# Two-layer graph network on one core: earlier table loads and scaling on ScalarE, doubled columns and one bank per tile for the table's products, node pieces of VectorE in another order

**Trace summary.** How to read it: one execution, slowest core, us unless ns; L and a number is a source line. 1 busy time by engine, 2 the same in 40 slices (tenths; PEclk the granted TensorE clock), 3 DMA queues, 4 the chain that set the end, 5 groups by cost and what they waited for, 6 DMA issues and landing times.

```text
span 4189.0 us, 99099 instructions
## 1 busy us (share of the span) xinstructions
PE 3710.4 (89%) x24040; PEld 3016.8 (72%) x24040; DVE 3467.6 (83%) x12532; ACT 670.2 (16%) x1319; POOL 3115.1 (74%) x3250
## 2 busy tenths in 40 slices
PE   6888898988989999898978888988888898889888
PEld 5676676766767777676767777777777777777776
DVE  5888888888888888888868888888888888888887
ACT  1011111111121111111111111111111111111111
POOL 4777777777777777777757777777777777777776
PEclk9999999999999999999989999999999999999998
DMA  4333333333333333333322333333333333333322
GB/s 118 75 81 83 82 82 82 82 83 82 82 82 82 82 82 83 82 81 81 82 65 73 76 74 76 75 76 76 74 76 76 76 76 75 76 77 74 76 74 67
DMA packets 471037, 330.12 MB, mean 79 GB/s; under 512 B 300929, under 2 KB 412864, under 8 KB 470972
## 3 DMA queue, kind: packets, MB, share of 16 engines
q0 software_dynamic: 155488, 265.53, 24.5%
q1 hardware_dynamic: 314188, 63.60, 7.6%
q10 hardware_dynamic: 1296, 0.24, 0.0%
HBM read 312.94 MB, written 16.06 MB: 79 GB/s over the span
## 4 chain that ended last, share of the span: by engine, by line
POOL 24%; issue 15%; DVE 5%; DMA 3%; PE 3%; DVEq 1%; POOLq 0%; SPq 0%; ACT 0%; ACTq 0%
POOL rows L486 24%; DMA rows<-table,src 3%; DVE sh_dot L771 1%; PE bank L1140 1%; DVE hot L760 1%; DVE prod L802 1%; DVE prod L798 1%; DVEq L832 1%; PE bank L1122 1%; PE bank L1105 1%; DVE prod L806 1%; PE bank L1142 1%; DVE sh_vec L766 0%; DVE acc L826 0%; DVE acc L819 0%
## 5 line engine op out<-in xcount | busy, mean ns | idle before, releaser
L486 POOL DMA_INDIRECT rows<-table,src x3224 | 3083.4, 956 | 1054.3 <-issue 924.5
L1140 PE MATMUL bank<-hot,prod 128*128 128x96 f32 x6448 | 1414.8, 302 | 429.3 <-DVE acc L826 386.8
L1140 PEld LDWEIGHTS bank<-hot,prod 128*128 128x128 f32 x6448 | 1028.1, 198 | 653.4 <-issue 429.4
L1142 PE MATMUL bank<-hot,prod 128*128 128x48 f32 x6448 | 1154.6, 262 | 0.0
L1142 PEld LDWEIGHTS bank<-hot,prod 128*128 128x128 f32 x6448 | 1020.8, 200 | 0.0
L555 ACT ACTIVATE hidden<-bank 128x256 f32<-128x256 f32 (+1 forms) x806 | 395.6, 491 | 2979.5 <-PE bank L1105 2978.8
L1105 PE MATMUL bank<-attr,fc1w 128*128 128x256 f32 (+1 forms) x1612 | 778.4, 567 | 3.2 <-ACT hidden L555 2.5
L766 DVE TENSOR_TENSOR sh_vec<-rows,sph 128x384 f32<-128x384 f32 x806 | 449.7, 558 | 379.0 <-DMA rows<-table,src 371.8
L798 DVE TENSOR_TENSOR prod<-bank,rows 128x256 f32<-128x256 f32 x1612 | 674.5, 418 | 99.5 <-PE bank L1122 5.2
L1122 PEld LDWEIGHTS bank<-fc2w,hidden 100*128 100x128 f32 x3224 | 590.8, 203 | 230.0 <-issue 212.7
L1118 PE MATMUL bank<-fc2w,hidden 128*128 128x384 f32 x1612 | 632.4, 518 | 0.0
(11 more groups left out here) (106 smaller groups left out, 1628.8 us busy)
## 6 DMA issues: line engine op xcount, KB each, us to landing
rows<-table,src POOLq DMA_INDIRECT x3224
attr<-in_attr SPq DMA_DIRECT2D x403, 32.0 KB
src<-in_src SPq DMA_DIRECT2D x806, 2.0 KB
sph<-in_sph SPq DMA_DIRECT2D x806, 8.0 KB
attr<-in_attr SPq DMA_DIRECT2D x403, 20.0 KB
x_in_t<-in_xt SPq DMA_DIRECT2D x49, 96.0 KB, 2.5
x_in<-in_x SPq DMA_DIRECT2D x49, 80.0 KB, 2.5
table<-maps SPq DMA_DIRECT2D x49, 80.0 KB, 2.2
```

Source lines behind the costliest of these rows:

```text
L486: return nc.gpsimd.indirect_dma_start(out=rows[:, k, t, :], out_offset=None, in_=d[f"table{l}"][0:NT * P, :], in_offset=bass.IndirectOffse ...
L1140: mm(ps[:, 0:AB_COLS], p[:, 0:C_AT], o[:, 0:SPH, :].rearrange("p b w -> p (b w)"), start=(t == 0), stop=last, skip_group_check=True)
L1142: done = mm(ps[:, AB_COLS:COUNT_COLS], p[:, C_AT:PROD], o[:, 0:SPH + 1:SPH, :], start=False, stop=last, skip_group_check=True)
```

**Starting point.**

| what | value |
|---|---|
| time, median of 3 runs | 4183.54 us (4182.41 to 4185.05) |
| profiled execution: its own time, and its span | 4190.84 us, 4189.0 us |
| busy share of the span: PE, PEld, DVE, POOL, ACT | 89%, 72%, 83%, 74%, 16% |
| first gather of layer 0, first gather of layer 1 | 78.37 us, 2143.67 us after the span's start |
| idle time of GpSimd before those two | 45.9 us, 27.0 us |
| DMA engines between 40 and 60 us | 80% busy, 216 GB/s |
| mean duration of a weight load of the table's products | 333 ns |

**Reference program.**

```python
f0, f1 = x0 @ Wl1_0 * a * inv8, einsum('num,uv->nvm', x1, Wl1_1) * a * inv32   # per node: the table
h = silu(edge_scalars @ Wfc1)                     # per edge, 16 -> 64
w0, w1, w2, w3 = split(h @ Wfc2)                  # 192 columns
e0, e1 = f0[edge_src], f1[edge_src]               # gather of 160 floats per edge
mid0, mid1 = w0 * e0 * sh0, w3 * einsum('eum,em->eu', e1, sh1) / sqrt(3)
mid2, mid3 = w1[:, :, None] * e0[:, :, None] * sh1, w2[:, :, None] * e1 * sh0
n0..n3 = segment_sum(mid0..mid3, edge_dst) / count
conv = node products of n0..n3; alpha = [n0, n1] @ Wa
x = layernorm(x + sc + alpha * conv)              # sc: x times Wsc0, Wsc1
```

**Patch.**

- SP queues the four loads of layer 0's table weight right behind the first quad (before, ScalarE queued them); ScalarE queues node_a and the destination indices; GpSimd zeroes acc before it queues its weight loads.
- ScalarE scales the table weight; VectorE did.
- TensorE begins with WARM = 2 matmuls of zeros with 512 columns. In the table's products each column of the weight is given twice, and each tile has a PSUM bank of its own (before, two tiles shared one); a product waits for the pair four before it (before, eight).
- VectorE takes a pair's tiles out of PSUM by one operation each; index preparation starts after five of its pairs (before, two); the scaling of the other weights stands between pairs.
- The count of edges outside the window moves from the start to between the layers, on VectorE and TensorE.
- VectorE's step is put in another order: sums and the window's one-hot come first, then the node pieces, all in one place ahead of the operation that waits for the gathered rows; the node pieces are spread over later steps (STATS 8, ROOT and NORM 9, TRANS 10).

```diff
 BEHIND = 3
+WARM = 2

...
     assert head + BODY * n_bodies <= base[NT - 2] + 4
-    LOAD, STAGE, CONV, GATE, MIX, ROOT, RECIP, NORM = 4, 4, 5, 5, 6, 7, 7, 8
-    TRANS, COPY, MAPS, OUT, RESID, CLEAR = 9, 10, 11, 12, 12, 13
-    STORE = (17, 13)
+    LOAD, STAGE, CONV, BASE, GATE, MIX, STATS, ROOT, NORM = 4, 4, 5, 5, 6, 7, 8, 9, 9
+    TRANS, COPY, MAPS, OUT, RESID, CLEAR = 10, 11, 11, 12, 12, 13
+    STORE = (17, 14)
     ADDED = BODY * BEHIND - 1
...

-            for q in range(min(QUAD_SLOTS, n_quads)):
+            load_quad(0)
+            sp.wait_ge(nodew_zeroed, 1)
+            for dst, source in table_loads:
+                sp.dma_start(dst, source).then_inc(nodew_in, 16)
+            for q in range(1, min(QUAD_SLOTS, n_quads)):
                 load_quad(q)
...
             nc.gpsimd.iota(row_i[:, :], pattern=[[1, P]], base=0, channel_multiplier=-1).then_inc(iota_made, 1)
+            nc.gpsimd.memset(acc[:, :, :], 0.0).then_inc(acc_zeroed, 1)
             nc.gpsimd.iota(bound_i[:, :, :], pattern=[[P, -(-n_bounds // BODY)], [0, BODY]], base=0,
                            channel_multiplier=0).then_inc(iota_made, 1)
-            pool.dma_start(dst_i[:, :], d["dst"]).then_inc(index_in, 16)
-            pool.dma_start(first_i[:, :], d["first"].partition_broadcast(P)).then_inc(index_in, 16)
             pool.wait_ge(weights_zeroed, 7)
             for dst, source in pool_loads:
                 pool.dma_start(dst, source).then_inc(more_weights_in, 16)
-            nc.gpsimd.memset(acc[:, :, :], 0.0).then_inc(acc_zeroed, 1)

...
         def _(act):
-            act.wait_ge(nodew_zeroed, 1)
-            for dst, source in table_loads:
-                act.dma_start(dst, source).then_inc(nodew_in, 16)
             act.dma_start(node_a[:, :], d["node_a"]).then_inc(node_a_in, 16)
+            act.dma_start(dst_i[:, :], d["dst"]).then_inc(index_in, 16)
+            act.dma_start(first_i[:, :], d["first"].partition_broadcast(P)).then_inc(index_in, 16)
+            act.wait_ge(zeros_made, 1)
+            nc.scalar.copy(std[:, 0:1], zeros[:, 0:1])
             act.wait_ge(weights_zeroed, 7)
             todo = list(act_loads)

             def weight_in():
                 dst, source = todo.pop(0)
                 act.dma_start(dst, source).then_inc(weights_in, 16)
+            act.wait_ge(nodew_in, 16 * len(table_loads))
+            nc.scalar.activation(nodew[0][:, 0, 0:MUL0], nodew[0][:, 0, 0:MUL0], ACT.Copy, scale=1.0 / math.sqrt(MUL0))
+            nc.scalar.activation(nodew[0][:, 0, MUL0:FEAT], nodew[0][:, 0, MUL0:FEAT], ACT.Copy,
+                                 scale=1.0 / math.sqrt(MUL1)).then_inc(nodew_ready, 1)
             for _ in range(4):
...
                 for i in range(pair_tiles(q, j)):
-                    done = nc.scalar.activation(rows[:, q % RING, 2 * j + i, :], bank[p % 8][:, i * FEAT:(i + 1) * FEAT],
+                    done = nc.scalar.activation(rows[:, q % RING, 2 * j + i, :], bank[(2 * p + i) % 8][:, 0:FEAT],
                                                 ACT.Copy, scale=node_a[:, 4 * q + 2 * j + i:4 * q + 2 * j + i + 1])
...
                                                1.0 / math.sqrt(MUL1), None, ALU.mult)
-            dve.wait_ge(nodew_in, 16 * len(table_loads))
-            scale_nodew(0, 0).then_inc(nodew_ready, 1)
             nc.vector.memset(x_in_t[:, :, :, :], 0.0)
             nc.vector.memset(x_t[:, :, :, :], 0.0)
             for l in range(2):
                 nc.vector.memset(convyz[l][:, :, :], 0.0)
-            nc.vector.memset(zeros[:, :], 0.0)
             nc.vector.memset(eps[:, :], LN_EPS)
...
                         dve.wait_ge(table0_stored[q % RING], 16 * (q // RING))
-                    nc.vector.tensor_tensor(
-                        rows[:, q % RING, 0:n_t, :],
-                        bank[p % 8][:, 0:n_t * FEAT].rearrange("p (t f) -> p t f", t=n_t),
-                        node_a[:, 4 * q:4 * q + n_t].unsqueeze(2).broadcast_to([P, n_t, FEAT]),
-                        ALU.mult).then_inc(pair_dve, 1)
+                    for i in range(n_t):
+                        done = nc.vector.tensor_tensor(
+                            rows[:, q % RING, i, :], bank[(2 * p + i) % 8][:, 0:FEAT],
+                            node_a[:, 4 * q + i:4 * q + i + 1].broadcast_to([P, FEAT]), ALU.mult)
+                    done.then_inc(pair_dve, 1)
             mine = [(p, q) for p, (q, j) in enumerate(pairs) if j == 0]

             dst_by_chunk = "p (c t) -> p c t"
-            table_pairs(2)
+            table_pairs(5)
             dve.wait_ge(iota_made, 3)
+            dve.wait_ge(index_in, 32)
             nc.vector.tensor_copy(iota[:, :], iota_i[:, :])
-            own(nc.vector.tensor_scalar(ident[:, :], row_i[:, :], 0.0, None, ALU.is_equal))
-            dve.wait_ge(index_in, 32)
             own(nc.vector.tensor_copy(first_f[:, :], first_i[:, :]))
...
             table_pairs(1)
-            own(nc.vector.tensor_scalar(inside[:, :], dst_rel[:, :], float(WIN), None, ALU.is_lt))
...
-            nc.vector.tensor_tensor(n_inside[:, :], n_inside[:, :], n_late[:, :], ALU.subtract).then_inc(counted, 1)
-            table_pairs(2)
             dve.wait_ge(weights_in, 16 * len(act_loads))
             dve.wait_ge(more_weights_in, 16 * len(pool_loads))
             third = 1.0 / math.sqrt(VEC)
             scale_nodew(0, 1)
             scale_nodew(1, 0)
             own(scale_nodew(1, 1))
+            table_pairs(1)
+            own(nc.vector.tensor_scalar(ident[:, :], row_i[:, :], 0.0, None, ALU.is_equal))
             for l in range(2):
...
             table_pairs(len(mine))
-            dve.wait_ge(total_done, 1)
-            nc.vector.tensor_scalar(n_outside[:, :], bank[7][0:1, 0:1], -1.0, float(n_slots),
-                                    ALU.mult, ALU.add).then_inc(outside_ready, 1)
+
+            def count_outside():
+
...
+                nc.vector.tensor_tensor(n_inside[:, :], n_inside[:, :], n_late[:, :],
+                                        ALU.subtract).then_inc(counted, 1)
+                dve.wait_ge(total_done, 1)
+                nc.vector.tensor_scalar(n_outside[:, :], bank[1][0:1, 0:1], -1.0, float(n_slots),
+                                        ALU.mult, ALU.add).then_inc(outside_ready, 1)

...
                 def step(c, k, tile):
+                    if in_range(c - 3, C):
+                        add_sums(l, c - 3, k - 3)
+                    if in_range(c, C):
+                        windows(l, c, k)
                     if l == 0 and tile(RESID) is not None:
                         resid(tile(RESID))
                     if tile(NORM) is not None:
+                        invert_std(l, tile(NORM))
                         norm(l, tile(NORM))
+                    if tile(STATS) is not None:
+                        stats_in(l, tile(STATS))
+                        aggregate(l, tile(STATS))
                     if tile(MIX) is not None:
                         mix_in(l, tile(MIX))
-                    if in_range(c - 3, C):
-                        add_sums(l, c - 3, k - 3)
-                    if tile(MIX) is not None:
-                        stats_in(l, tile(MIX))
-                    if tile(GATE) is not None:
-                        gate_first(l, tile(GATE))
+                    if l == 0 and tile(GATE) is not None:
+                        invert_count(tile(GATE))
+                        scale_by_a(tile(GATE))
+                        gate_in(tile(GATE))
+                    if l == 0 and tile(BASE) is not None:
+                        base_in(tile(BASE))
                     if in_range(c, C):
-                        windows(l, c, k)
-                    if tile(MIX) is not None:
-                        aggregate(l, tile(MIX))
-                    if l == 0 and tile(GATE) is not None:
-                        gate_second(tile(GATE))
-                    if in_range(c, C):
+                        spreads(l, c, k)
                         products(l, c, k, 0)
-                    if l == 0 and tile(GATE) is not None:
-                        gate_third(tile(GATE))
-                    if in_range(c, C):
                         products(l, c, k, 1)
-                    if l == 0 and tile(GATE) is not None:
-                        gate_last(tile(GATE))
-                    if tile(RECIP) is not None:
-                        invert_std(l, tile(RECIP))
                 over_steps(dve, step, base[NT - 1] + (RESID if l == 0 else NORM))
                 if l == 0:
+                    count_outside()
                     dve.wait_ge(acc_cleared, NT)
...
             mm = nc.tensor.matmul
+            pe.wait_ge(zeros_made, 1)
+            for _ in range(WARM):
+                mm(bank[7][:, :], zeros[:, :], zeros[:, :].unsqueeze(1).broadcast_to([P, 4, P]), start=True, stop=True)
             pe.wait_ge(nodew_ready, 1)
             K = VEC * MUL1
             for p, (q, j) in enumerate(pairs):
                 if j == 0:
```

(64 more changed lines are left out.)

**After the run.** The kernel now needs 0.86% less time.

The changed kernel takes 4147.97 us (median of four runs, 4145.17 to 4149.46) against 4183.18 us for the kernel before (its median with a fourth run; 4183.54 above is of three): 35.2 us less, ratio 0.9914 with a 95% interval of 0.9897 to 0.9932. The profiled execution took 4145.17 us with a span of 4143.4 us.

What follows compares the result with a forecast made beforehand. GpSimd's gathers pace both layers (about 1.26 us x 3224 = 4060 us), so the change acts only outside them. Terms: -23 (start) - 7 (tiles) + 1 (late weights) + 1.5 (between layers) = about -28, to 4155 us, range 4143 to 4177.

Steps and rivals of the forecast that it cites:

- The table's first product was to come 23 us earlier: At the start: scaling on ScalarE and earlier loads bring the first product from 32.67 to about 9.5 us, 23 us earlier.
- The table was to be made 7 us faster: Table's products at the start: about 0.70 us per tile instead of 0.85, so 49 tiles gain about 7 us.
- 1 us lost to weights that land late: At the start: VectorE's wait for late weights loses 1 us.
- 0.70 us per tile: Table's products: estimated time per tile, from about 0.65 for products and 2.7 us of transfers per four tiles.
- my terms gave 29: Start terms: first product 23 us earlier, tiles 7 us faster, 1 us lost to late weights.
- doubled columns bring TensorE's full clock: Table's products: if warm-up and doubled columns fail at this, 0.55 us more per tile, 27 us, about 4190 us; slower: 0.05.
- the reordered node pieces stay in VectorE's slack: VectorE's step in the layers: the new order of node pieces fits in its slack; no term in the sum.
- 956 ns as the price of a gather: GpSimd in both layers: 3,224 gathers of 956 ns each, 0.3 us apart, their number unchanged.
- Between the layers 1 to 2 us were to be lost: Between the layers: last tile's convolution stands behind the previous tile's norm, 1 to 2 us lost.
- The count of edges that was moved there: Between the layers: the moved count overlaps layer 1's first gathers; no term in the sum.

**Why the prediction was right, and where it was not.**

The forecast was 28 us less than before, 4155 us, with 4143 to 4177 us as range; 4147.97 us was measured, 35.2 us less. The main cause is the earlier start: the first gather came at 51.19 instead of 78.37 us, and with the old order of VectorE's step put back and all else of the change kept, the kernel took 26.8 us less than before. The rest came from the new order of VectorE's step, which the forecast had put at nothing: alone, in the kernel before, it gave 8.3 us.

- The table's first product was to come 23 us earlier: right. It moved from 32.67 to 9.41 us, 23.3 us, because ScalarE scales the table's weight in 0.26 us beside GpSimd's memset of the accumulator, where VectorE had needed 20.69 us. With VectorE scaling again in the changed kernel the first product came at 22.30 us, just after the memset's end: 12.9 us are the choice of the engine, and the rest VectorE too would have got, since the memset now starts at 1.14 instead of 11.47 us. The Trainium skill, page "SBUF — State Buffer", section "Who interferes with whom", says that a VectorE operation in a two-port mode, which a scaling by a constant can take, and a GpSimd operation block each other for the whole instruction, while ScalarE waits for neither; the traces agree (20.69 and 11.83 us on VectorE, both ending with the memset, 0.26 on ScalarE).
- The table was to be made 7 us faster, with 1 us lost to weights that land late: the direction was right, the size off. From first product to last take-out the stage went from 42.5 us (32.67 to 75.17) to 38.3 (9.41 to 47.68), 4.2 us. I had 0.70 us per tile throughout, and it was 0.78; the clock was 0.50 for about the first 5 us and again for 6.9 us. The late weights made VectorE wait 8.1 us, not 1, since GpSimd queues its share of them only behind its memset, from 22.7 us on; but with that wait moved behind the table the first gather came only 0.5 to 1.5 us sooner, since transfers then kept the DMA engines 98% busy. At the first gather 27.2 us were gained; my terms gave 29.
- That doubled columns bring TensorE's full clock was the assumption whose failing would have led to 4190 us: it held. With single columns the granted clock stayed at 0.50 for all 42 us; with doubled ones it rose about 5 us after the first product. The two warm-up matmuls did not carry the full clock to the products: it was 0.50 when the first product ran, 4.6 us after them. No run left them out.
- That the reordered node pieces stay in VectorE's slack, and so give nothing, is the step that failed. VectorE's slack was right, but VectorE's work is not free for GpSimd: an operation with two SBUF inputs holds up a gather that starts just behind it, and gathers set the pace. I read 956 ns as the price of a gather, where 946 is the price and the rest was waiting. In the kernel before, all 138 gathers that started 0.05 to 0.35 us behind the start of such an operation took over 1.0 us; with the new order alone 77 started there. With those two VectorE operations replaced by memsets the gathers of over 1.0 us fell from 181 to 26, and layer 0 from 2037.3 to 2016.8 us (the whole kernel got no faster by it, since 44 stops of 4.3 us came in layer 1). The same section of the Trainium skill's page says that a VectorE instruction with two SBUF inputs contends with a GpSimd instruction that reads SBUF; the runs agree (a gather reads its row numbers there, and 181 were long with these operations, 26 without). How the gain divides between the layers is not settled: in single profiles layer 1 varied by as much with the old order (2025.6 and 2017.8 us).
- Between the layers 1 to 2 us were to be lost, since the last tile's convolution now stands behind the previous tile's norm: it was 0.6 us. From the last gather of layer 0 to the first of layer 1 it went from 27.96 to 28.53 us. The count of edges that was moved there cost no gather a wait: it ran from 3.3 us before layer 1's first gather to 3.7 us after it.

**What to carry to other kernels.**

Where one engine paces the kernel, compare the median of its operation with the mean (here 946 and 956 ns): what lies above the median can be a wait inside the operation, and an engine with slack may cause it by where its operations fall. Keep late work ahead of the wait that sets the rhythm, so that the operations behind it start at a fixed place. In a start-up, look for a small operation with an absurd duration (here 20.69 us for 64 columns) and try it on another engine (here ScalarE, 0.26 us); after that look at the transfers before giving anyone credit for removing waits.

**What was not expected of the hardware.**

- A gather is held by a 0.55 us VectorE operation with two SBUF inputs only if it starts shortly behind that operation's start. In the kernel before, the 138 that started 0.05 to 0.35 us behind it took up to 1.31 us and ended 1.36 to 1.38 us after its start, whenever they had begun; those that started 0.40 to 0.60 us behind it took the usual 0.946.
- TensorE's clock stayed at 1.2 GHz under 42 us of unbroken products of 64 and 96 columns, and rose under the same products with 128 and 192 columns about 5 us after the first one.
- The granted clock of a window can be shown as 1.00 where durations say otherwise: with the wait for the other weights moved behind the table the first products kept the spacing of the half clock while the profile had 1.00 from 10.4 to 16 us.
- With memsets in place of the two-input operations, two more VectorE instructions per chunk, 44 stops of 4.3 us came in layer 1's loop and none in layer 0's, with 260 instead of 38 packets of instruction loading. That the loading causes the stops is not shown.
